# Attention and expert layer on eight cores: statistics two groups ahead in the first stage, and rotations, small bank uses, first values and the gamma product moved to other slots

**Profile.** How to read it: one execution, slowest core, us unless ns; L and a number is a source line. 1 busy time by engine, 2 the same in 40 slices (tenths; PEclk the granted TensorE clock), 3 DMA queues, 4 the chain that set the end, 5 groups by cost and what they waited for, 6 DMA issues and landing times. The chain is left out here.

```text
span 2637.7 us, 46487 instructions; the slowest of 8 cores (2613.6 to 2637.7 us)
## 1 busy us (share of the span) xinstructions
PE 2072.8 (79%) x17505; PEld 988.8 (37%) x17625; DVE 827.4 (31%) x1840; ACT 1321.9 (50%) x1498; POOL 452.1 (17%) x445
## 2 busy tenths in 40 slices
PE   2445888698899987988989876732888888888996
PEld 1222242142332422423324222321555555555563
DVE  4343453444434435344444113451011111111111
ACT  2325777587788786977979981110111111111111
POOL 2000000000100000001000000123334444444441
PEclk9667899899999998998999997755899999999998
DMA  7222233323342332432233326179999999999994
GB/s 202 72 72 52 49 62 70 52 53 73 61 79 51 69 71 47 77 64 58 58 64 67 65 51 185 21 77 180 308 289 296 299 292 296 292 298 298 299 301 108
DMA packets 74793, 361.29 MB, mean 137 GB/s; under 512 B 15416, under 2 KB 28328, under 8 KB 48560
## 3 DMA queue, kind: packets, MB, share of 16 engines
q0 software_dynamic: 44048, 305.64, 45.3%
q1 hardware_dynamic: 30528, 52.68, 8.4%
HBM read 384.74 MB, written 104.28 MB: 185 GB/s over the span
## 5 line engine op out<-in xcount | busy, mean ns | idle before, releaser
L509 ACT ACTIVATE arena<-PB,arena 128x1024 bf16<-128x1024 f32 x1024 | 1070.6, 1113 | 284.4 <-PE PB L422 260.5
L1092 ACT ACTIVATE arena<-PB,arena 128x256 bf16<-128x256 f32 x368 | 149.5, 474 | 680.5 <-PE PB L1034 390.3
L422 PE MATMUL PB<-arena 64*128 64x512 bf16 x2048 | 411.2, 397 | 67.5 <-ACT arena L509 35.2
L433 PE MATMUL PB<-arena 128*64 128x512 bf16 x2048 | 428.5, 415 | 16.2 <-DVE arena L642 14.1
L1034 PE MATMUL PB<-arena 128*128 128x256 bf16 x2944 | 349.1, 277 | 41.9 <-issue 33.9
L1014 PE MATMUL PB<-arena 128*128 128x512 bf16 x1426 | 327.0, 386 | 2.9 <-issue 0.7
L1034 PEld LDWEIGHTS PB<-arena 128*128 128x128 bf16 x2944 | 289.0, 99 | 103.0 <-issue 61.9
L345 PE MATMUL PB<-arena 128*64 128x512 bf16 x1536 | 278.4, 416 | 39.3 <-DVE arena L575 36.2
L422 PEld LDWEIGHTS PB<-arena 64*128 64x128 bf16 x2048 | 104.3, 93 | 324.1 <-issue 297.0
L433 PEld LDWEIGHTS PB<-arena 128*64 128x64 bf16 x2048 | 113.6, 107 | 259.4 <-issue 259.4
L1014 PEld LDWEIGHTS PB<-arena 128*128 128x128 bf16 x1472 | 144.5, 99 | 169.6 <-issue 11.6
(11 more groups left out here) (134 smaller groups left out, 1453.6 us busy)
## 6 DMA issues: line engine op xcount, KB each, us to landing
w1b<-w1t POOLq DMA_DIRECT2D x32, 1024.0 KB, 8.7
w2b<-w2t POOLq DMA_DIRECT2D x32, 1024.0 KB, 8.0
arena<-x_roll SPq DMA_DIRECT2D x48, 512.0 KB, 6.0
arena<-arena SPq DMA_DIRECT2D x384, 32.0 KB, 1.9
out<-arena SPq DMA_DIRECT2D x16, 512.0 KB
arena<-wp POOLq DMA_DIRECT2D x8, 768.0 KB, 8.2
x2d<-arena SPq DMA_DIRECT2D x16, 256.0 KB, 4.1
arena<-wo POOLq DMA_DIRECT2D x1, 2048.0 KB, 18.6
```

The costliest lines, as they stand in the source:

```text
L422: r = e.matmul(pb[(n % 2) * 2 + hp], a_k[p % 2][hp * 64:(hp + 1) * 64, j * 128:(j + 1) * 128], a_q[p % 2][hp * 64:(hp + 1) * 64, c * 512:( ...
L433: r = e.matmul(pb[4][hp * 64:hp * 64 + 64, :], a_v[p % 2][:, j * 128 + hp * 64:j * 128 + hp * 64 + 64], a_p[:, (n % NP) * 1024 + hp * 512: ...
L509: e.activation(out=a_p[:, (n % NP) * 1024:(n % NP + 1) * 1024], in_=PB[:, (n % 2) * 1024:(n % 2 + 1) * 1024], func=AF.Exp, bias=s_bias[:, ...
L1092: r = e.activation(out=e_h[t % 2][:, hf * TS:(hf + 1) * TS], in_=pb[(8 * t + n) % 3][:, hh * TS:(hh + 1) * TS], func=AF.Relu, bias=e_b1[t ...
```

**Starting point.**

- time, median of 3 runs: 2669.7 us (2632.78 to 2686.34)
- profiled execution: 2639.41 us, span of its slowest core 2637.7 us
- TensorE, VectorE, ScalarE busy: 79%, 31%, 50% of the span
- mean granted TensorE clock of the cores: 0.893 to 0.900
- 50 to 100 us: TensorE 16.94, VectorE 23.55, ScalarE 15.53 us busy, clock 0.69
- 100 to 150 us: TensorE 20.74, VectorE 24.98, ScalarE 9.89 us busy, clock 0.70
- 900 to 1100 us: TensorE 174.45, VectorE 86.88, ScalarE 156.10 us busy, clock 0.94
- 1300 to 1500 us: TensorE 177.74, VectorE 72.30, ScalarE 173.39 us busy, clock 0.97

**Computes.**

```python
def attn(x, gamma, Wq, Wkv, W_bilinear, Wo):      # x is already normalised once, [4, 4096, 1024]
    mu = jnp.mean(x, axis=-1, keepdims=True)
    var = jnp.var(x, axis=-1, keepdims=True)
    xn = (x - mu) / jnp.sqrt(var + LN_EPS) * gamma
    q = xn @ Wq
    kv = xn @ Wkv
    k, v = jnp.split(kv, 2, axis=-1)
    ...
    q, k, v = map(to_heads, (q, k, v))             # 16 heads of 64
    q = apply_rotary(q, cos, sin) * DHEAD ** (-0.5)
    k = apply_rotary(k, cos, sin)
    kt = jnp.einsum('bhnd,hde->bhne', k, W_bilinear)
    sim = jnp.einsum('bhid,bhjd->bhij', q, kt)
    attn = jax.nn.softmax(sim, axis=-1)
    out = jnp.einsum('bhij,bhjd->bhid', attn, v)
    ...
    return out @ Wo

x = x + attn(_layernorm(x), gamma, Wq, Wkv, W_bilinear, Wo)
x = x + ffn(_layernorm(x), W1, b1, W2, b2, Wg, bg)
```

**Change tried.** In the first stage VectorE computes the statistics of group g+2 before it drains the projections of group g (before: of group g+1), and the rotations of group g come after that, ahead of the drains of group g+1. In the attention steps a rotation moves from slot 3 of the unit after its projection to slot 0 of the unit behind that. The norm of a query chunk moves from slot 2 to slot 1 and the bilinear product from slot 4 to slot 3, on TensorE and VectorE alike. The values of the first key tile of a chunk are multiplied one step later, together with those of the second. GpSimd's gamma product moves from the third of a pair's four chunks to behind the last copy of its fourth.

```diff
@@ gpsimd
                         if k == 0 and p + 2 < NPAIR:
                             w_load(p + 2)
-                        if k == 2 and p + 2 < NPAIR:
-                            w_scale(p + 2)
...
                         e.dma_start(out=w2b[r0:r0 + 128, :], in_=w2t[r0:r0 + 128, :]
                                     ).then_inc(idle_st, 16)
+                        if k == 3 and p + 2 < NPAIR:
+                            w_scale(p + 2)
@@ tensor
                     if o == 2 and 1 <= k <= 8:
                         norm(p, "k", k - 1)
-                    if o == 2 and 11 <= k <= 14:
+                    if o == 1 and 11 <= k <= 14:
                         norm(p, "q", k - 11)
-                    if o == 4 and 10 <= k <= 13:
+                    if o == 3 and 10 <= k <= 13:
                         bilinear(p, k - 10)
...
-                    values(n)
+
+                    if n % 32 == 1:
+                        values(n - 1)
+                    if n % 32:
+                        values(n)
@@ vector
+                def first_ropes(g):
+                    rope(0, "k", g)
+                    if g < 4:
+                        rope(0, "q", g)
+
                 def first_units(g):
+                    if g:
+                        first_ropes(g - 1)
                     raw_out(0, "k", g)
                     if 1 <= g <= 4:
                         q_out(0, g - 1)
                     if g < 4:
                         raw_out(0, "q", g)
                     norm_out(0, "k", g)
-                    rope(0, "k", g)
                     v_out(0, g)
-                    if g < 4:
-                        rope(0, "q", g)
                     if 1 <= g <= 4:
                         norm_out(0, "q", g - 1)
 
                 def piece(p, k, o):
+                    if o == 0 and 2 <= k <= 13:
+                        rope(p, "k" if k <= 9 else "q", k - 2 if k <= 9 else k - 10)
                     if o == 2 and 1 <= k <= 8:
                         norm_out(p, "k", k - 1)
-                    if o == 2 and 11 <= k <= 14:
+                    if o == 1 and 11 <= k <= 14:
                         norm_out(p, "q", k - 11)
-                    if o == 3 and 1 <= k <= 12:
-                        rope(p, "k" if k <= 8 else "q", k - 1 if k <= 8 else k - 9)
-                    if o == 4 and 10 <= k <= 13:
+                    if o == 3 and 10 <= k <= 13:
                         q_out(p, k - 10)
...
                 e.wait_ge(cst_in, 32)
-                for g in range(9):
-                    if g < 8:
-                        stats(g)
+
+                stats(0)
+                stats(1)
+                for g in range(8):
+                    if g + 2 < 8:
+                        stats(g + 2)
                     if g == 1:
                         e.wait_ge(tab_in, 32)
-                    if g:
-                        first_units(g - 1)
+                    first_units(g)
                 shift(0)
+                first_ropes(7)
```

**Outcome.** Run time went down by 7.3%.

The changed kernel takes 2450.15 us (median of 4 runs, 2444.22 to 2467.42), beside 2663.23 us of the kernel before (4 runs). The ratio is 0.9275, with a 95% interval from 0.9167 to 0.9383. The profiled execution took 2447.49 us. In some executions of a kernel the cores of one half of the chip are granted a lower clock and take longer (0.81 to 0.82 instead of 0.89 to 0.90 as a mean of the span, in one execution of the kernel before); the ratios and the profiles leave those out.

A forecast was written before the change was run, and what follows sets the result against it. The prediction took TensorE's waits for VectorE to limit both stages, VectorE then bounding the first and TensorE being fuller in the steps. 45 + 70 + 20 = 135 us off 2669.7 gave about 2535 us, range 2460 to 2605.

The forecast's parts named there:

- The direction: Whole kernel: faster with a chance of 0.88, within 2% with 0.10, slower with 0.02.
- TensorE's waits for squares: Attention steps: 43.5 us, read as a rotation waiting for small DMAs with the next drain behind; new order puts drain ahead.
- the waits for bilinear products: Attention steps: TensorE waits 36.2 us for drained bilinear products, seven times, close to the six gamma products, which move away.
- The wait for the accumulator: Attention steps: TensorE waits 14.1 us for the accumulator; the change gives it a step of slack.
- first stage: First stage: a group takes 20 to 22 us while queries are projected, less later; some 45 us off the stage.
- TensorE's waits in the steps: Attention steps: 70 of 94 us of TensorE's waits for squares, bilinear products and the accumulator counted as saved.
- granted clock in the steps: Attention steps: 20 us saved, as fewer gaps lower the granted clock less; it stood at 0.94.
- three kinds: Attention steps: TensorE's waits for squares (43.5 us), drained bilinear products (36.2 us) and the accumulator (14.1 us).
- ScalarE left room for all this: Attention steps: ScalarE's exponentials, 1024 times 1.05 us, leave room for the savings.
- the two limits named: First stage: VectorE as the bound with 16.3 us of work a group, and the loads of x limiting it further.
- the other limit: First stage: loads of x issued about when VectorE would now ask for them, 6.0 us to land one.
- The way to a slower end: 28 bilinear products each wait 3 to 4 us, about 100 us, and exposed x loads eat the first-stage gain; near 2710 us.

**Why the time came out lower than predicted.**

**The direction and the main mechanism were right.** The prediction read TensorE's waits for squares as rotations that wait for their small DMAs with the next drain behind them in VectorE's list. This is the main cause of the measured gain. With the rotations of the attention steps alone moved three slots later, behind the next drain, the kernel took 0.9573 of the time of before (0.9517 to 0.9628), and the steps fell from 1313.6 to 1200.3 us. With only these rotations put back in the changed kernel the steps took 1316.0 us, all of the 145.3 us that the change had won there.

**Why the small DMAs were late** was not in the prediction. The copies of the experts' weights, 64 of 1024 KB, made them late. With these copies taken out of the steps and nothing else changed, VectorE's waits for the small DMAs fell from 264.0 to 76.0 us, TensorE's waits for VectorE from 101.3 to 23.4 us, and the steps from 1313.6 to 1203.3 us. The change leaves the copies in place. It gives the small DMAs three more slots and takes the next drain from behind the rotation. No run parts the two, but with the rotations alone moved VectorE's own waits for the small DMAs fell to 43.0 us, and with the whole change to 24.4 us: most DMAs had landed when the rotation's turn came. The prediction counted only on the order, by which a rotation could wait on without holding a drain.

**One reading was half right: the waits for bilinear products.** The prediction put 36.2 us of them down to the gamma product, because they came seven times and the product runs six times in the steps, and counted them as saved by moving it. With the gamma product alone moved the kernel was slower, 1.0075 of before (1.0048 to 1.0102), and these waits rose to 53.5 us (52.1 us instead of 30.8 us as a mean over the cores). They are again the wait for a late rotation, which stands ahead of the drain of the bilinear product in VectorE's list. In the kernel before, four of the seven lasted 3.48 to 3.62 us, as the product held the rotation; the same wait came six times, 3.6 us each, with the weight copies away. The other three lasted 7.05 to 7.53 us, as the rotation waited 7.38 to 9.74 us for its small DMAs.

Moving the product alone turned all seven into the second kind. In the old order GpSimd issued a weight copy right behind the product (product at 327.30, copy at 332.56), when the small DMAs of the rotation there had mostly landed. Without the product the copy goes out earlier, and the rotation waited 7.08 to 9.97 us for its small DMAs all seven times. The product had shielded the rotation from the copy. With the rotations alone moved, and the product in its old place, TensorE waited 3.2 us for the bank instead of 36.2 us, and 18.6 us ahead of the bilinear product itself.

**The wait for the accumulator** was 14.1 us on the profiled core alone, from two waits of 6.8 us; the mean over the cores was 5.3 us. The prediction counted on the step of slack for it. It fell to 1.3 us as well with only the first stage changed, without that step, so its going is not shown to come from the slack.

**The terms.**

| term of the sum | predicted | measured |
|---|---|---|
| first stage | 45 us | 51.8 us |
| TensorE's waits in the steps | 70 us | 100.1 us |
| granted clock in the steps | 20 us | 44.9 us |
| sum | 135 us | 196.8 us, less 2.5 us in the rest |

The measured column compares the two profiled executions, as a mean over the cores.

The steps were mis-sized, in both terms. The waits were too small in two ways. Only three kinds were counted, 94 us on the profiled core, while all of TensorE's waits for VectorE in its steps were 117.5 us, and 70 of 94 us were taken as saved where nearly all went (0.9 us were left there). The clock was the larger miss in proportion; the prediction gave no working for its 20 us. At 0.95 to 0.96 of full speed on the eight cores, the lower level, half of the upper, took 8 to 10% of the steps. The same matmuls were busy 1175.5 us before and 1130.6 us after, when the mean was 0.99 to 1.00. ScalarE left room for all this, as predicted: TensorE's waits for it in the steps are 28.2 us on the profiled core of the changed kernel, no longer than 0.9 us each.

**The clock follows the gaps.** In every run in which the waits for VectorE stayed near 100 us, the clock of the steps was 0.95 to 0.96, and in every run in which they fell to about 24 us or less it was 0.99 or more, whether the rotations were moved or the copies taken away. The order in time shows which led: with the copies away TensorE stood six times for 3.63 us in the steps, and on that core the clock fell to its lower level six times after their start, each within 1.5 us of the end of such a wait. The Trainium skill's page "TensorE: Matmul & The Clock Gate", section "HAM oscillation — how this bites in real kernels", describes this: waits for data between bursts of matmuls let the clock fall, and the next burst starts at the lower one. These runs agree.

**The first stage came out close, by one of the two limits named.** The transposes stopped waiting, as argued. VectorE did not become the bound: it was busy 26.44 and 27.33 of 50 us in two stretches of the stage. The prediction gave it 16.3 us of work a group, but its 7.2 us of drains hold 2.4 us of waits in the same timeline, so that the work is about 14 us. The loads of x, the other limit, did hold it up, as they are issued behind the small DMAs of the queries: the statistics waited 4.60 us for x, and a group took 22.4 us instead of 28.4 us, against 20 to 22 us predicted. With the first stage alone changed, the first exponential started at 187.4 us instead of 239.4, and the steps stayed no longer than before.

**The way to a slower end did not come.** The prediction feared that bilinear products only three slots behind their rotations would wait 3 to 4 us each. They did not: in the changed kernel's steps TensorE waits 0.9 us in all for VectorE on the profiled core, and 1.2 us as a mean over the cores.

**The place of the gamma product mattered last.** With it put back in the changed kernel the steps took 1183.1 us instead of 1168.3, and VectorE's square of a query chunk took 3.68 us beside it. So of the 145.3 us in the steps the rotations alone gave 113.3 us, and the other 32 us need the rotations first: 14.8 us are lost when only the gamma product goes back, and the remaining 17 us were not split between the bank uses and the first values.

**What to carry to other kernels.**

In an engine's list, put an operation that waits for a DMA behind the drains that another engine needs, and as many slots from its DMA as buffers allow. Small DMAs may land early at the median and still be late beside large copies: here they took 1.9 us from issue to landing at the median, and VectorE waited up to 9.9 us for four of them. Before a wait is put down to the operation next to it, look at what stood ahead of it in the same list, and take away one suspect at a time. When many waits of TensorE go, count the granted clock too: here its busy time itself got 44.9 us shorter.

**What the runs showed of the hardware.**

A VectorE product of two SBUF operands, 0.42 us at the median, took up to 5.30 us in the kernel before while GpSimd ran the gamma product (5.31 us), and at most 0.43 us in the changed kernel, where the gamma product runs beside drains from PSUM. The durations are min/median/max in ns:

```profile
L558 DVE TENSOR_TENSOR arena<-arena x96: 412/425/5300, 54.5 to 1386.5; 128x512 bf16<-128x512 bf16 x96
```

```profile
L562 DVE TENSOR_TENSOR arena<-arena x96: 414/420/427, 71.0 to 1175.8; 128x512 bf16<-128x512 bf16 x96
```

The first is the kernel before, the second the changed one. A piece of the timeline of before shows one such case, on VectorE and on GpSimd:

```profile
504.87 4.73 DVE L558 TENSOR_TENSOR arena<-arena 128x512 bf16<-128x512 bf16 x1 [4.22 <-DMA arena<-arena]
509.52 0.41 DVE L559 TENSOR_TENSOR arena<-arena 128x512 bf16<-128x512 bf16 x1
```

```profile
504.00 5.31 POOL L291 TENSOR_TENSOR arena<-arena 128x3072 bf16<-128x3072 bf16 x1 [19.16 <-ACT arena L509]
```

The product on VectorE starts 0.87 us after GpSimd's and ends 0.29 us after it. On this core each of the six gamma products in the steps holds one rotation so, for 1.23 to 5.30 us, and each time VectorE's product ends about 0.3 us after GpSimd's. The Trainium skill's page "SBUF — State Buffer", section "Who interferes with whom", says that a VectorE instruction with two SBUF inputs contends with a GpSimd instruction that reads SBUF, that the shared ports are an exclusive lock, and that the order of issue decides who blocks; these six pairs agree.

With TensorE kept fed, the clock stayed at its upper level for all but the first few us of the steps, over 1160 us on end, on seven of the eight cores, all eight busy at once; on the eighth it fell once, for 6.8 us.
